# Splitting w_up on ScalarE and VectorE behind the first applied tiles, instead of on GpSimd

**Profiler page.** One profiled execution on the slowest core, in us unless ns is written; L12 is line 12 of the kernel. 1 busy time (PEld: TensorE's weight loads), 2 busy tenths in 40 slices (PEclk: granted clock), 3 DMA queues, 4 the chain that ended last, 5 costly groups with the idle time before them and its releaser, 6 DMA issues.

```text
span 1186.9 us, 26727 instructions
## 1 busy us (share of the span) xinstructions
PE 1135.3 (96%) x8252; PEld 1078.7 (91%) x8253; DVE 626.1 (53%) x1678; ACT 494.7 (42%) x1381; POOL 28.9 (2%) x21
## 2 busy tenths in 40 slices
PE   5899799879999999999999999999999999999997
PEld 5688677679999999999999999999999999999996
DVE  5455454455546454646464645454645555554542
ACT  3133112244444444545353535353544454444442
POOL 1000340000000000000000000000000000000000
PEclk9899999979999999999999999999999999999998
DMA  7331486543223231323222222223231313132310
GB/s 272 128 116 63 146 271 211 180 124 109 70 60 90 52 91 50 89 53 85 73 66 73 65 74 65 77 61 86 56 94 48 91 50 97 48 96 53 89 31 19
DMA packets 100170, 108.96 MB, mean 92 GB/s; under 512 B 18320, under 2 KB 71312, under 8 KB 99130
## 3 DMA queue, kind: packets, MB, share of 16 engines
q1 hardware_dynamic: 91946, 88.60, 27.1%
q10 hardware_dynamic: 6928, 12.76, 2.9%
q0 software_dynamic: 1152, 5.64, 1.6%
HBM read 86.04 MB, written 20.88 MB: 90 GB/s over the span
## 4 chain that ended last, share of the span: by engine, by line
PE 88%; SPq 4%; DVE 3%; DMA 2%; issue 2%; ACT 1%; DVEq 0%; ACTq 0%
PE bank L732 41%; PE bank L775 23%; PE bank L567 4%; PE bank L568 4%; PE bank L569 4%; PE bank L746 3%; PE bank L805 2%; DMA xs<-in_x 1%; PE bank L714 1%; PE bank L713 1%; PE bank L688 1%; SPq L378 1%; DMA wd<-in_w_down 1%; DVE xl L1074 1%; PE bank L794 1%
## 5 line engine op out<-in xcount | busy, mean ns | idle before, releaser
L1031 ACT ACTIVATE sg<-bank 128x256 f32<-128x256 f32 (+1 forms) x176 | 67.4, 383 | 371.4 <-PE bank L746 371.2
L1423 DVE TENSOR_TENSOR sg<-sg,bank 128x256 f32<-128x256 f32 (+1 forms) x176 | 73.9, 420 | 274.9 <-ACT sg L1031 274.8
L732 PE MATMUL bank<-xt_hi,wg_hi 128*128 128x256 f32 (+1 forms) x704 | 201.2, 286 | 0.0
L732 PE MATMUL bank<-xt_lo,wu_hi 128*128 128x256 f32 (+1 forms) x704 | 199.2, 283 | 0.0
L732 PE MATMUL bank<-xt_lo,wg_hi 128*128 128x256 f32 (+1 forms) x704 | 199.0, 283 | 0.0
L732 PE MATMUL bank<-xt_hi,wg_lo 128*128 128x256 f32 (+1 forms) x704 | 198.3, 282 | 0.0
L732 PE MATMUL bank<-xt_hi,wu_hi 128*128 128x256 f32 (+1 forms) x704 | 198.1, 281 | 0.0
L732 PE MATMUL bank<-xt_hi,wu_lo 128*128 128x256 f32 (+1 forms) x704 | 197.8, 281 | 0.0
L775 PE MATMUL bank<-w_hi,act_hi 128*128 128x274 f32 (+1 forms) x704 | 161.5, 311 | 0.4 <-ACT act_hi L837 0.4
L775 PE MATMUL bank<-w_lo,act_hi 128*128 128x274 f32 (+1 forms) x704 | 152.7, 298 | 0.0
L775 PE MATMUL bank<-w_hi,act_lo 128*128 128x274 f32 (+1 forms) x704 | 152.1, 298 | 0.0
(11 more groups left out here) (209 smaller groups left out, 1862.6 us busy)
## 6 DMA issues: line engine op xcount, KB each, us to landing
bst<-in_b_gu SPq DMA_DIRECT2D x128, 96.0 KB, 3.0
ad<-in_a_down SPq DMA_DIRECT2D x128, 88.0 KB, 2.0
bst<-in_b_gu SPq DMA_DIRECT2D x128, 76.0 KB, 2.6
xs<-in_x SPq DMA_DIRECT2D x136, 64.0 KB, 2.4
x_sorted<-x1o ACTq DMA_DIRECT2D x34, 256.0 KB, 2.5
agu<-in_a_gu SPq DMA_DIRECT2D x128, 64.0 KB, 1.9
xo<-x_sorted SPq DMA_DIRECT2D x128, 64.0 KB, 1.8
out<-xo SPq DMA_DIRECT2D x124, 64.0 KB, 1.6
```

The costliest lines, as they stand in the source:

```text
L732: pe.matmul(part, weights[k][:, c, cols], (xt_hi, xt_lo)[m][:, c, :], start=(c == 0 and n == 0 and part is parts[0]), stop=False, skip_gro ...
L1031: act.activation(sg[f % 2][0:FW[f], :], gu_bank[f % 2][0:FW[f], 0:GT], ACT.Silu).then_inc(silu_done, 1)
L1423: dve.tensor_tensor(s, s, gu_bank[f % 2][0:FW[f], GT:2 * GT], ALU.mult).then_inc(mul_done, 1)
```

**Old kernel.**

| what | value |
|---|---|
| time, median of 3 runs | 1192.8 us (1189.13 to 1194.73) |
| the profiled execution | 1188.77 us, span 1186.9 us |
| TensorE matmuls, busy | 1135.3 us, 96% |
| VectorE / ScalarE / GpSimd busy | 626.1 / 494.7 / 28.9 us |
| GpSimd: w_up high, four copies | 5.4 us |
| GpSimd: w_up low, four subtractions | 13.6 us |
| TensorE's waits for the low part of x, 100 to 230 us | 10.2 us in 6 waits, the longest (the stage's first) 3.8 us |
| granted TensorE clock, mean | 0.98 of full speed |

**Reference program.**

```python
gate = lora_add(jnp.einsum('bnh,fh->bnf', x, W_gate), x, A_gate, B_gate)
up = lora_add(jnp.einsum('bnh,fh->bnf', x, W_up), x, A_up, B_up)
act = jax.nn.silu(gate) * up
down = lora_add(jnp.einsum('bnf,hf->bnh', act, W_down), act, A_down, B_down)
...
x = x + _L0_ffn_ref(_L0_cond_ref(x, L0_cond_weight, itok_B_3_7), ...)
x = x + _L1_ffn_ref(_L1_cond_ref(x, L1_cond_W_gate, L1_cond_W_up, ...), ...)
```

**Patch.** ScalarE and VectorE each run the first 12 tiles as straight code, not in the loop (VectorE had the first 6 so before). Behind the split of x at t = 2, 4, 6 and 8 each also splits one piece of w_up. GpSimd only issues loads: piece n of w_up waits, from the third on, for the copy of piece n - 2; w_gate's piece n waits for both splits of w_up's piece n, and for the load before it.

```diff
@@ ScalarE
+            for t in range(ST_PEELED):
+                split_x(t + 2, t + 2, 0)
+                if t in (2, 4, 6, 8):
+                    split_stage(t // 2 - 1, wu_hi[:, t // 2 - 1, :])
+                store_x1(t, t % 2)
+            with act.Fori(ST_PEELED // LT, (2 * NPAIR - 2) // LT) as it:
-            with act.Fori(0, (2 * NPAIR - 2) // LT) as it:
                 tiles_and_next(LT, it * LT, it * (LT // XS))
@@ VectorE
-            tiles_and_next(0, 0, LT)
-            with dve.Fori(1, (2 * NPAIR - 2) // LT) as it:
+            for t in range(ST_PEELED):
+                evac_x1(t, t % 2, t // 2 * 16)
+                split_x(t + 2, t + 2)
+                if t in (2, 4, 6, 8):
+                    split_stage(t // 2 - 1, wu_lo[:, t // 2 - 1, :], wu_hi[:, t // 2 - 1, :])
+            with dve.Fori(ST_PEELED // LT, (2 * NPAIR - 2) // LT) as it:
                 tiles_and_next(it * LT, 0, LT)
@@ GpSimd
-            load(0, "w_up")
-            load(1, "w_up")
             for n in range(KC):
-                pool.wait_ge(stage_loaded[n], 16)
-                pool.tensor_copy(wu_hi[:, n, :], stage[n][:, :]).then_inc(stage_hi, 1)
+                if n > 1:
+                    pool.wait_ge(stage_hi, n - 1)
+                load(n, "w_up")
+            for n in range(KC):
                 pool.wait_ge(stage_hi, n + 1)
-                pool.tensor_tensor(wu_lo[:, n, :], stage[n][:, :], wu_hi[:, n, :].bitcast(F32), ALU.subtract).then_inc(stage_lo, 1)
-                if n + 2 < KC:
-                    load(n + 2, "w_up")
-            pool.wait_ge(stage_lo, KC)
-            for n in range(KC):
+                pool.wait_ge(stage_lo, n + 1)
                 if n > 0:
                     pool.wait_ge(stage_loaded[n - 1], 32)
                 load(n, "w_gate")
```

More of the change, by code:

```diff
@@ L339, in lora_cols @@
             return table[:, f, c0:c0 + DR].rearrange("p (b r) -> p b r", r=R)
+        ST_PEELED = 2 * LT
         ST_W = 2 * KC
@@ L926, in _, with split_stage @@
             last_tile = count(act, LAST_TILE)
+            def split_stage(n, dst):
+                src, loaded, turn = slot(n)
+                act.wait_ge(loaded, 16 * turn)
+                act.wait_ge(stage_hi, n)
+                copy(dst, src[0:dst.shape[0], 0:dst.shape[1]]).then_inc(stage_hi, 1)
             def tiles_and_next(n, t, turns):
@@ L942, in _ @@
                 store_x1(last_tile + k, k)
[L945 to L949, removed]
             for n in range(KC, ST_W):
@@ L1313, in tiles_and_next, with split_stage @@
                     split_x(t + i + 2, at + i + 2)
-            tiles_and_next(0, 0, LT)
-            with dve.Fori(1, (2 * NPAIR - 2) // LT) as it:
+            def split_stage(n, dst, hi):
+                dve.wait_ge(stage_hi, n + 1)
+                dve.wait_ge(stage_lo, n)
+                lo(dst, slot(n)[0][0:dst.shape[0], 0:dst.shape[1]], hi).then_inc(stage_lo, 1)
+            for t in range(ST_PEELED):
[4 more added lines that the diff above has]
+            with dve.Fori(ST_PEELED // LT, (2 * NPAIR - 2) // LT) as it:
                 tiles_and_next(it * LT, 0, LT)
@@ L1322, in _ @@
                 evac_x1(last_tile + k, k, last_tile * 8)
[L1325 to L1328, removed]
             for n in range(KC, ST_W):
```

**After the run.** Change in run time: -0.25%.

| | before | after |
|---|---|---|
| median of 20 runs each | 1190.01 us | 1187.84 us |
| lowest to highest | 1186.62 to 1195.76 us | 1184.4 to 1191.42 us |
| the profiled execution, and its span | 1188.77 us, 1186.9 us | 1189.08 us, 1187.3 us |

The ratio after/before is 0.9975, 95% interval 0.9964 to 0.9986: about 3.0 us less (1.7 to 4.3 us). It rests on all runs of both kernels; the two medians alone lie 2.2 us apart. So the pair of traces tells what changed inside the stage, and only the timed runs tell what it is worth.

What follows compares the result with a forecast made beforehand. TensorE sets the pace with 34 tiles, one every 2.74 us, but is idle 6.4 us early on. Removing 3.9 us, less 1 to 2 added, plus about 0.5 from earlier loads, gains 3 us: 1190 us, between 1186 and 1194.

Steps and rivals of the forecast that it cites:

- What it removes, up to 3.9 us of waiting: Two VectorE splits of x beside GpSimd's subtraction, 2.46 and 2.35 us too long; 2.46 plus at most 1.49 us comes back.
- What it adds, four copies and four subtractions that just fit behind a tile, 1 to 2 us: ScalarE copies of 1.42 us, VectorE subtractions of 1.67 us; next split of x still lands about 0.3 us early.
- A gap of about 1 us: In TensorE where x comes late, as behind the first w_up subtraction placed on VectorE: about 1 us expected.
- The w_gate loads start some 10 us earlier and may relieve the third stretch, 0 to 2 us: Third of three stretches from 134 to 186 us, 2.28 us idle waiting for x; loads may end earlier, 0 to 2 us.
- The strongest way to the other side: Late x store and two stacked weight loads delay x: 1 us behind each of four splits, 2 us in transfers; 1195 us.
- The tail of the kernel stays: The kernel's part behind the last tile follows that tile, so its length was expected not to change.

Runs made afterwards that it cites:

- low part back on GpSimd: The kernel after, with the four subtractions for w_up's low part on GpSimd again, copies left on ScalarE: 1187.94 against 1190.26 us, ratio 0.9985.
- high part back on GpSimd: The kernel after, with the four copies for w_up's high part on GpSimd again, subtractions left on VectorE: 1187.14 against 1190.26 us, ratio 0.9970.
- work repeated on GpSimd: The kernel after, with GpSimd repeating four copies and four subtractions in place behind the 21st tile: 1191.55 against 1190.56 us, ratio 1.0009.
- straight code alone: The kernel before, with ScalarE and VectorE running the first 12 tiles as straight code, GpSimd still splitting w_up: 1191.33 against 1190.26 us, ratio 1.0006.

**Why the prediction was right about the time, and where one of its steps missed.**

The forecast was 1190 us, 3 us below the 1192.8 us known then, within 0.5%. Measured were 1187.84 us against 1190.01 us, medians of 20 runs each and 2.2 us apart; over all runs the ratio is 0.9975 (0.9964 to 0.9986), 3.0 us. The absolute time lies 2.2 us under the forecast because the median of three runs of the kernel before stood 2.8 us above that of twenty. That the gain came out at 3 us is in part luck: of the forecast's terms (3.9 us of waiting removed, 1 to 2 us of work added, about 0.5 us from earlier loads) the first was too large, the last was nothing, and a path that it did not count (a held split makes x late) may have helped; no run prices it.

The main cause of the gain is that GpSimd's work on the 128x1376 pieces no longer keeps VectorE's split of x standing. Before, the 34 splits took 29.6 us in sum, single ones up to 3.15 us; after, 23.3 us, 0.69 us each. When the four pieces of work were repeated on GpSimd in a part of the stage where TensorE had no gap before and after the change, the splits were stretched up to 2.89 us, TensorE got 1.94 us of gaps (0.59 us of them with no releaser in the profile), and the time came to 1191.55 us, level with the kernel before; the same work on ScalarE and VectorE made 0.34 us of gaps and 1188.66 us. The difference, 2.9 us, is about the gain that was measured (3.0 us), though the gaps in these tiles account for only 1.6 us of it in the one trace of each kernel.

- *What it removes, up to 3.9 us of waiting:* right in kind, too large in the direct wait. The 2.46 us by which a split was stretched in TensorE's path went, and 0.44 us behind another one. But of the 1.49 us that the prediction gave to that other one, 1.05 us stood ahead of the ninth tile, where x was late: ScalarE's copy had waited 4.13 us for it. So the direct wait was 2.9 us. What the prediction did not count is that a held split also makes x late: SyncE asks for the ninth tile's x only when the seventh tile's split has ended, and GpSimd had held that split for 0.88 us. The rest of what VectorE got back (6.3 us in sum) was in slack.
- *What it adds, four copies and four subtractions that just fit behind a tile, 1 to 2 us:* nearly right. The copies took 1.34 us instead of the 1.42 us assumed, the subtractions 1.59 us instead of 1.67 us, and tiles follow each other every 2.72 us, not 2.74 us. Repeated where x is never late, the next split ended 0.48 us or more before TensorE wanted it (0.3 us expected), and the trace has at most one gap of 0.34 us from it. The timed runs allow for more: 0.9986 (0.9972 to 1.0001) with the repeated work against 0.9975 without, about 1.3 us, with intervals that overlap. A gap of about 1 us was expected behind the first piece, and 1.17 us stood there, but not for the reason given: VectorE was through with the subtraction and the bias addition 0.64 us before x's copy arrived, and ScalarE had waited 2.32 us for x to land.
- *The w_gate loads start some 10 us earlier and may relieve the third stretch, 0 to 2 us (about 0.5 us in the sum):* this step failed. They did start 11 us earlier, but the idle time from 166 to 186 us fell only from 2.28 to 1.91 us, and that from 146 to 166 us grew from 1.49 to 3.49 us: two weight loads left 0.5 us apart and made the ninth tile's x later still, a gap of 2.57 us where 1.05 us had been, with about 1.7 us more for the nine matmuls at the lower clock behind it. With the w_gate loads held back to 161.77 us that gap was gone, others of 1.60, 1.16, 0.87, 0.34 and 0.22 us stood at other tiles, and the ratio stayed 0.9975 (0.9959 to 0.9990). So the earlier loads moved the late x from one stretch to another and gave nothing that the time shows.
- *The strongest way to the other side, late x behind the splits and the stacked loads, 1195 us:* the trace after has just such gaps, so the mechanism exists. But the same eight weight loads run beside x in both kernels, and the change moved the waits: from 133 to 186 us TensorE waited 6.4 us for splits of x before and 5.6 us after.
- *The tail of the kernel stays:* right. From the end of the last tile's matmuls to the end of the span it was 955.2 us before and 954.2 us after, and 952.7 to 955.2 us in all eight traces, while their spans go from 1182.8 to 1192.3 us.
- *The straight code:* the prediction gave it no price, and alone it took 1191.33 us against 1190.26 us, ratio 1.0006 (0.9992 to 1.0021).

What stays open is how the 3 us are shared out inside the early part of the stage, and how much of them the subtractions alone are worth. With only the low part back on GpSimd, two of its four subtractions made gaps of 0.40 and 1.98 us, but the time was 1187.94 us against 1190.26 us, ratio 0.9985 (0.9971 to 0.9999), and that can't be told from the kernel after. With only the high part back on GpSimd it was 1187.14 us, ratio 0.9970 (0.9955 to 0.9984). Late x and the clock behind a gap differ from trace to trace by as much: where only later tiles had been changed, the ninth tile's gap was 2.57, 3.19 and 3.54 us.

**What to carry to other kernels.**

A long GpSimd instruction that reads SBUF is not free work beside VectorE: a short VectorE subtraction of two SBUF operands on the path waited until it ended (and 0.55 us more) in 22 cases here, and the profile shows that as a long duration and not as idle time. Compare the durations of equal instructions before moving anything: 3.15 us against 0.69 us for the same shape is the sign. Work put behind a tile on VectorE and ScalarE is cheap as long as the next tile's input has slack; when it moves loads too, look at what they now meet. And look at what a short wait sets off: here the end of one split started the load of x two tiles on, so a split that was held also made x late.

**What the runs showed of the hardware that I had not expected.**

- Even GpSimd's copy held VectorE's two-operand subtraction: 128x1376 copied in 1.33 us, and a split issued beside it took 1.48 us (high part back on GpSimd, 145.66 us), ending 0.54 us after the copy.
- The same subtraction of 128x1376 took 1.59 us on VectorE and 3.1 to 3.5 us on GpSimd.
- The clock behind a gap is not a matter of the gap's length alone. After 2.57 us of idle time the matmuls ran at the lower level until 3.7 us later; after 2.67 us (before), 2.35 us (high part back on GpSimd) and 3.54 us (work repeated on GpSimd) they ran at full pace at once, after 4.25 us (straight code alone) again at the lower one. After 3.35 us (work repeated on GpSimd) they began at full pace and went to the lower level 1.1 us later, from 146.44 to 149.42 us.
